# Capped attention on one core: split float32r scores, two banks for the value products, key sums and GpSimd's work in another order

## The chip, the cores and the metric

The kernel runs on 1 core of one Trainium2 chip. The metric is the time of one execution in microseconds (us). Before the change its median is 3451.16 us over 3 runs (3450.19 to 3454.64).

## What is computed

A two-layer model on 2 sequences of 1024 tokens with 128 features. The change touches only the attention of the second layer, cut here to what matters:

```python
q = x @ Wq; k, v = split(x @ Wkv)              # 16 heads of 64
q = q / |q| * (q_gamma + 1) * 8                # per head
k = k / |k| * (k_gamma + 1) * 8
sim = tanh(q . k / 50) * 50 * 64 ** -0.5       # all 1024 keys for each query
out = softmax(sim) @ v
return out @ Wo
```

## The kernel before

**Stages.** The program runs six stages one after the other: a norm, causal attention, six windowed layers, a second norm, the capped attention (`capped_attention`, from L1557) and the experts. The capped attention lasts from about 2508 to 3270 us of the profiled execution.

**Pairs, halves, slots.** It goes over 8 pairs of heads (g). A pair has two halves, one for each sequence, and a half has 8 slots (i, or p inside the half). A slot handles 512 queries against 256 keys for both heads e of the pair. Four slots make a unit: one block of 512 queries against all 1024 keys. So a half has two units (its slots 0 to 3 and 4 to 7).

**What a slot does.** PE makes the scores of the next slot (`scores`, L1633): for two key tiles k and two heads e one float32 product of 64 contracted rows and 512 columns into `psS`, which takes four banks and exists once. Head 0 lies in array rows 0 to 63, head 1 in rows 64 to 127. ACT takes the tanh from `psS` to `prob` (L1775), then the exp in place (L1778). PE multiplies `prob` with V into `psO` (`values`, L1644; head 1 in the upper 64 columns of the array), accumulating over the four slots of a unit. DVE adds the two key tiles of `prob` (`add_pair`, L1888): in the first slot of a unit straight into `acc`, in the other three into `pairs`. GpSimd (POOL) adds `pairs` to `acc` (`add_keys`, L1815). The next tanh waits until the pair before last has been added (`pair_done`), because `prob` has two buffers.

**The end of a unit.** DVE copies `psO` to `heads` (`unit_out`, L1877); the next unit's first value product waits for that copy, since `psO` is one bank. PE sums `acc` over partitions with a matrix of ones (`key_sums`, L1684), after the unit's three `add_keys`. DVE takes the reciprocal (L1893), POOL multiplies it with `heads` into `OT` (`divide`, L1807), PE multiplies by Wo (`project_out`, L1694), DVE adds that to x (`add_out`, L1898).

**Work for the next half.** Between these, PE projects queries and keys of the next half (`queries_keys`, L1657, four times), its values (`values_in`, L1665, twice) and transposes them after the norm (`transposes`, L1673, four times). DVE copies the projections to `qk` (L1852) and `V` (L1858); POOL squares (`squares`, L1787), DVE reduces and bounds (`norms`, L1869 and L1872), POOL takes the power -0.5 (`norms`, L1791) and scales (`normed`, L1800, called hat below); DVE moves the transposed heads to Q or K times a factor (`heads_out`, L1863). `norms(0)`, `squares(0)` and hat 0 are for the first four token tiles, number 1 for the other four.

**What sets the order.** Everything is written out by hand: each engine's loop is a fixed sequence and waits on semaphores. In one half PE's order is, slot by slot: scores of the next slot, a piece A, values, a piece B. A is: queries_keys, key_sums, queries_keys, values_in, transposes (K, 0), key_sums, transposes (K, 1), transposes (Q, 1). B is: queries_keys, queries_keys, values_in, project_out, none, transposes (Q, 0), none, project_out. These 14 pieces are the uses 0 to 13 of the half; they take the two banks of `psP` in turn, and each waits until the use before last has been read out (`pp_out`). A copy of the next pair's factors (L1920, DVE) stands at the start of half 1. POOL's order in a half: squares 0, norms 0, divide, add_keys 1, hat 0, squares 1, add_keys 2, norms 1, add_keys 3, hat 1, add_keys 5, divide, add_keys 6, add_keys 7. SP only loads weights of the next pair (L1610 and after), and its order is not touched.

**The opening.** The first half's Q and K are made by ACT (`first_heads`, L1760). The routing of the last stage is worked out by DVE in pieces during the opening and the first half.

Of the kernel before, what the change touches and what calls it, by code (L numbers as in the profile page):

```python
# [20 lines left out]
F32R = mybir.dt.float32r  # L21
# [4 lines left out]
P = 128  # L26
B, S, D = 2, 1024, 128
N = B * S
# [1528 lines left out]
def capped_attention(nc, m, d):  # L1557
# [11 lines left out]
    with ExitStack() as ctx:  # L1569
# [10 lines left out]
        Q = sb("Q", [P, N])  # L1580
        K = sb("K", [P, N])
# [7 lines left out]
        psO = ps("psO", [P, QW])  # L1589
        psP = ps("psP", [P, 2, BANK])  # L1590
        names = ("s_ps tanh_done exp_done pv_ps pair_done sum_done heads_done pp_ps pp_out sq_done "
                 "red_done ss_done rn_done hat_done ot_ready factor_done cleared rchain").split()
        (s_ps, tanh_done, exp_done, pv_ps, pair_done, sum_done, heads_done, pp_ps, pp_out, sq_done,
         red_done, ss_done, rn_done, hat_done, ot_ready, factor_done, cleared, rchain) = sems = [sem(name) for name in names]
# [26 lines left out]
        def _(pe):  # L1621
            def scores(g, i):
                b, qh, kp = i // HALF % B, i // KP % 2, i % KP
                pe.wait_ge(tanh_done, START + g * SLOTS + i)
                if i % HALF == 0:
                    pe.wait_ge(pp_out, use(g, i, 0) - 3)
                elif i % HALF == 2:
                    pe.wait_ge(pp_out, use(g, i, 0) - 1)
                for k in range(2):
                    keys = slice(b * S + (2 * kp + k) * P, b * S + (2 * kp + k + 1) * P)  # L1630
                    for e in range(2):
                        h = slice(64 * e, 64 * e + 64)
                        last = nc.tensor.matmul(psS[:, k, e, :], K[h, keys], Q[h, b * S + qh * QW:b * S + (qh + 1) * QW],  # L1633
                                                start=True, stop=True)
                last.then_inc(s_ps, 1)

            def values(g, i):
                b, kp = i // HALF, i % KP
                pe.wait_ge(exp_done, START + g * SLOTS + i + 1)
                if kp == 0:  # L1640
                    pe.wait_ge(heads_done, unit(g, i // KP))
                for k in range(2):
                    for e in range(2):
                        last = nc.tensor.matmul(psO[64 * e:64 * e + 64, :], V[:, b * TB + 2 * kp + k, 64 * e:64 * e + 64],  # L1644
                                                 prob[:, i % 2, k, e, :], start=kp == 0 and k == 0,
                                                stop=kp == KP - 1 and k == 1)
                last.then_inc(pv_ps, 1)
# [61 lines left out]
            for g in range(0, PAIRS):  # L1709
                for i in range(SLOTS):  # L1710
# [8 lines left out]
                    elif p == 1:  # L1719
                        key_sums(use(g, i, 2), 2, g, 2 * half)  # L1720
# [6 lines left out]
                    elif p == 5:  # L1727
                        key_sums(use(g, i, 9), 9, g, 2 * half + 1)
# [7 lines left out]
                    elif p == 1:  # L1736
                        queries_keys(use(g, i, 3), 3, b, 2)
# [4 lines left out]
                    elif p == 5:  # L1742
                        transposes(use(g, i, 10), 10, groups + 1, 0, 0)
# [6 lines left out]
        def _(act):  # L1750
# [8 lines left out]

            def first_heads(i):  # L1760
                for j, x in enumerate((1, 0)):
                    act.wait_ge(pp_ps, START + 7 + 2 * i + j)
                    nc.scalar.activation((Q, K)[x][:, i * CH:(i + 1) * CH], psP[:, j, :], ACT.Copy, scale=fac[:, x:x + 1])\  # L1763
                        .then_inc(pp_out, 1)

            act.wait_ge(factor_done, START + 2)
            first_heads(0)
            for g in range(0, PAIRS):
                for i in range(SLOTS):
                    if (g, i) == (0, 1):  # L1770
                        first_heads(1)
# [10 lines left out]
        def _(pool):  # L1782
# [41 lines left out]
            for g in range(0, PAIRS):  # L1824
                for half in range(B):
# [5 lines left out]
                    divide(use(g, i, 2), use(g, i, 0) - 1)  # L1831
                    add_keys(g, i + 1)
                    normed(b, 0, groups, use(g, i, 0) - 1)
                    squares(use(g, i, 5), b, 1, groups + 1)
                    add_keys(g, i + 2)
                    norms(1, groups + 1)
# [3 lines left out]
                    divide(use(g, i, 9), use(g, i, 8))  # L1840
# [5 lines left out]
        def _(dve):  # L1846
# [13 lines left out]
            def heads_out(n, u, b, i, x):  # L1860
                dve.wait_ge(pp_ps, n + 1)
                cols = slice(b * S + i * CH, b * S + (i + 1) * CH)
                v.tensor_scalar((Q, K)[x][:, cols], psP[:, u % 2, :], fac[:, x:x + 1], None, ALU.mult)\  # L1863
                    .then_inc(pp_out, 1)
# [9 lines left out]
            def unit_out(g, n):  # L1874
                dve.wait_ge(pv_ps, START + g * SLOTS + KP * (n + 1))
                dve.wait_ge(ot_ready, unit(g, n) + 1)
                v.tensor_copy(heads[:, :], psO[:, :]).then_inc(heads_done, 1)  # L1877
# [31 lines left out]
            norms(1, START + 1)  # L1909
            routing(nc, m, dve, chain, "compared")  # L1910
            dve.wait_ge(factor_done, START + 2)
            dve.wait_ge(pp_out, START + FIRST)
            for g in range(0, PAIRS):
                for half in range(B):
# [22 lines left out]
                    unit_out(g, 2 * half)  # L1937
# [14 lines left out]
                    unit_out(g, 2 * half + 1)  # L1952
                    add_out(use(g, i, 13), 13, 2 * half + 1)
            reciprocals(use(PAIRS, 0, 0), 0, PAIRS, 0)
# [330 lines left out]
```

## Time and profile before

| | |
|---|---|
| median of 3 runs | 3451.16 us (3450.19 to 3454.64) |
| profiled execution | 3455.23 us, its span 3453.4 us |
| granted clock, mean | 0.977 |
| busy share of the span | PE 89%, PEld 58%, DVE 73%, ACT 58%, POOL 71% |
| capped attention | about 762 us of the span |
| one pair of heads in it, steady | 89.2 us, one half 44.6 us |

PE is TensorE's matmuls, PEld its weight loads, DVE VectorE, ACT ScalarE, POOL GpSimd. A busy PE counts a matmul from its start to its modelled end, so the tail of one lies over the start of the next; the pace of PE is read from the starts. A line of the timeline gives start, duration, engine, line and operation, and in brackets the engine's idle time before it and what ended it.

### The profile page before, as it was taken

The numbers are of one execution on the slowest core, as the hardware profiler recorded it, in microseconds if no ns is written. First come the engines' busy times: TensorE is split into PE (matmuls) and PEld (weight loads), VectorE is DVE, ScalarE is ACT, GpSimd is POOL, SyncE is SP. The second block draws the span as 40 slices with busy tenths as digits, with TensorE's granted clock in tenths as the row PEclk, the third lists the DMA queues.
The fourth block names the chain that finished last, engine by engine and source line by source line (L and its number), as shares of the span: only waits on it lengthen the run. The fifth ranks groups of instructions, "written<-read, shape, count | busy, mean of one in ns | idle before, by whom it ended". The sixth has DMA issues, their size and how long they took to land. (4 is left out here: it accounts for less than half of the span.)

```text
span 3453.4 us, 93397 instructions
## 1 busy us (share of the span) xinstructions
PE 3084.5 (89%) x39684; PEld 1998.1 (58%) x39684; DVE 2514.4 (73%) x3458; ACT 2011.8 (58%) x3086; POOL 2451.2 (71%) x1630
## 2 busy tenths in 40 slices
PE   7999988978989899988898898999679999999899
PEld 3444444457767677776776676777434444444387
DVE  5666666657787787777778777777467777777677
ACT  4555555536666666666666666666346666666522
POOL 5444444469999998999889899998257777777600
PEclk8999999999999999999999999999889999999999
DMA  1000000022223222222322322222100000000001
GB/s 63 6 6 6 6 6 6 6 57 81 61 68 90 63 62 67 82 62 70 89 61 60 89 64 59 73 61 61 29 8 4 4 4 4 4 4 1 3 21 29
DMA packets 88955, 138.27 MB, mean 40 GB/s; under 512 B 19808, under 2 KB 36064, under 8 KB 87776
## 3 DMA queue, kind: packets, MB, share of 16 engines
q1 hardware_dynamic: 88544, 132.31, 14.2%
q8 instruction: 317, 5.19, 0.6%
q14 instruction: 94, 0.77, 0.1%
HBM read 30.53 MB, written 1.05 MB: 9 GB/s over the span
## 5 line engine op out<-in xcount | busy, mean ns | idle before, releaser
L1311 POOL TENSOR_TENSOR b_rn<-b_ss,minus_half 128x16 f32<-128x16 f32 x192 | 562.3, 2928 | 6.1
L510 POOL TENSOR_TENSOR a_prob<-a_prob,a_scale 128x1024 f32<-128x1024 f32 (+1 forms) x192 | 278.5, 1468 | 387.7 <-DVE a_scale L577 206.3
L1299 POOL TENSOR_TENSOR b_t<-b_t 128x1024 f32<-128x1024 f32 x192 | 456.8, 2379 | 125.4 <-DVE b_t L1152 123.5
L1775 ACT ACTIVATE c_prob<-c_psS 128x2048 f32<-128x2048 f32 x128 | 240.3, 1878 | 237.4 <-DVE c_pairs L1888 130.8
L1316 POOL TENSOR_TENSOR b_hat<-b_t,b_rn 128x1024 f32<-128x1024 f32 x192 | 365.7, 1905 | 13.7
L1815 POOL TENSOR_TENSOR c_acc<-c_acc,c_pairs 128x1024 f32<-128x1024 f32 x96 | 228.1, 2376 | 84.1 <-DVE c_pairs L1888 84.1
L446 ACT ACTIVATE a_prob<-a_psS,a_nmax 128x512 f32<-128x512 f32 (+3 forms) x384 | 219.8, 581 | 113.8 <-DVE a_nmax L551 112.5
L829 PE MATMUL b_psC<-ident,b_hat 128*128 128x128 f32 x1536 | 231.5, 282 | 58.5 <-ACT b_hid L1057 23.5
L1633 PE MATMUL c_psS<-c_Q,c_K 64*128 64x512 f32 x1032 | 261.8, 626 | 1.3 <-ACT c_Q L1763 0.8
L551 DVE TENSOR_REDUCE a_nmax<-a_psS 128x2 f32<-128x1024 f32 (+1 forms) x193 | 183.0, 948 | 105.1 <-PE a_psS L319 82.2
L1644 PE MATMUL c_psO<-c_prob,c_V 128*64 128x512 f32 x1024 | 246.8, 601 | 11.6 <-DVE c_heads L1877 11.6
L1778 ACT ACTIVATE c_prob<-c_prob 128x2048 f32<-128x2048 f32 x128 | 244.7, 1912 | 4.1
L829 PEld LDWEIGHTS b_psC<-ident,b_hat 128*128 128x128 f32 x1536 | 170.3, 142 | 125.8 <-issue 99.7
L1159 DVE TENSOR_REDUCE b_ss<-x 128x16 f32<-128x1024 f32 x192 | 232.0, 1208 | 10.6 <-ACT x L992 10.6
L1165 DVE TENSOR_REDUCE b_mx<-b_psD 128x16 f32<-128x1024 f32 x96 | 117.4, 1223 | 126.5 <-PE b_psD L851 125.8
L331 PE MATMUL a_psT<-ident,a_prob 128*128 128x128 f32 x1182 | 173.4, 281 | 39.4 <-ACT a_probT L427 28.4
L958 PE MATMUL b_psC<-xnT,b_wo 128*128 128x128 f32 x1536 | 203.2, 287 | 5.8 <-issue 4.9
L1001 ACT ACTIVATE b_prob<-b_prob 128x1024 f32<-128x1024 f32 x96 | 101.6, 1058 | 181.4 <-DVE b_prob L1169 181.2
L958 PEld LDWEIGHTS b_psC<-xnT,b_wo 128*128 128x128 f32 x1536 | 187.9, 197 | 26.5 <-issue 19.0
L851 PE MATMUL b_psD<-b_KT,b_QT 64*32 64x64 f32 x12288 | 159.4, 227 | 38.5 <-issue 38.5
L83 PE MATMUL b_psA<-b_w_hi,b_xs_hi 128*128 128x512 f32 x384 | 183.3, 477 | 9.8 <-DVE b_t L1152 6.8
L1149 DVE TENSOR_TENSOR b_t<-b_psB,rot 128x1024 f32<-128x1024 f32 x96 | 117.6, 1225 | 99.4 <-ACT x L992 97.8
(254 smaller groups left out, 7868.8 us busy)
## 6 DMA issues: line engine op xcount, KB each, us to landing
b_win<-b_v SPq DMA_DIRECT2D x576, 128.0 KB
b_win<-b_v SPq DMA_DIRECT2D x384, 64.0 KB
b_w_raw<-in_b_wqkv SPq DMA_DIRECT2D x5, 1536.0 KB, 7.8
b_wo<-in_b_wo SPq DMA_DIRECT2D x6, 512.0 KB, 3.4
e_w_gu<-in_e_gate_up SPq DMA_DIRECT2D x18, 128.0 KB, 2.0
b_w<-in_b_w SPq DMA_DIRECT2D x6, 341.0 KB, 3.3
a_wb<-in_a_wqkv SPq DMA_DIRECT2D x9, 192.0 KB, 2.3
a_wa<-in_a_wqkv SPq DMA_DIRECT2D x9, 192.0 KB, 2.3
```

Of the source, the lines that this page charges most:

```text
L510: nc.gpsimd.tensor_tensor(prob[:, i % 4, :, c * CH:c * CH + n], prob[:, i % 4, :, c * CH:c * CH + n], spread(scale[:, i % 2, c, :], 2, n), ...
L829: last = nc.tensor.transpose(dst[:, j * P:(j + 1) * P], src(j), m.ident[:, :])
L958: mm = nc.tensor.matmul(dst[:, 0:P], wo[:, hp, :], OT[:, hp, :], start=hp == 0, stop=hp == PAIRS - 1)
L1159: nc.vector.tensor_reduce(ss[:, x, :], sq[:, x, :].rearrange("p (h f) -> p h f", f=DH), AX.X, ALU.add)\
L1299: nc.gpsimd.tensor_tensor(t1[:, x, :], t1[:, x, :], t2[:, x, :], ALU.add).then_inc(pchain, 1)
L1311: nc.gpsimd.tensor_tensor(rn[:, x, :], ss[:, x, :], m.minus_half[:, 0:H], ALU.pow).then_inc(pchain, 1)
L1316: nc.gpsimd.tensor_tensor(hat[:, u, 1 - x, :].rearrange("p (hp e f) -> p e hp f", e=2, f=DH), t1[:, x, :].rearrange("p (e hp f) -> p e hp ...
L1633: last = nc.tensor.matmul(psS[:, k, e, :], K[h, keys], Q[h, b * S + qh * QW:b * S + (qh + 1) * QW], start=True, stop=True)
L1644: last = nc.tensor.matmul(psO[64 * e:64 * e + 64, :], V[:, b * TB + 2 * kp + k, 64 * e:64 * e + 64], prob[:, i % 2, k, e, :], start=kp == ...
L1775: nc.scalar.activation(prob[:, i % 2, :, :, :], psS[:, :, :, :], ACT.Tanh, scale=1.0 / SOFTCLAMP)\
L1778: nc.scalar.activation(prob[:, i % 2, :, :, :], prob[:, i % 2, :, :, :], ACT.Exp, scale=SOFTCLAMP * DH ** -0.5).then_inc(exp_done, 1)
L1815: nc.gpsimd.tensor_tensor(a, a, pairs[:, i % 2, :, :], ALU.add).then_inc(sum_done, 1)
```

## The change

It does this, all inside `capped_attention`:

- Q and K are held as two float32r parts each (`Q_hi`, `Q_lo`, `K_hi`, `K_lo`), and the scores are three products (hi hi, lo hi, hi lo) in place of one in float32. A slot then has 12 score products in place of 4.
- `heads_out` writes the upper part with a scaling from PSUM, waits for it (`upper_done`), and writes the lower part with a second instruction that reads PSUM and the upper part.
- `psO` gets a second bank; units take them in turn. The first value product of a unit waits for the copy of the unit before last. DVE's `unit_out` moves from right after a unit's last slot to one slot later or more.
- The first `key_sums` of a half moves from piece A of slot 1 to piece B, the queries_keys that stood there to piece A; the second moves from A of slot 5 to B, the transposes (Q, 0) from B to A. DVE's reads follow, and DVE's `norms(0)` now comes behind the unit's copy and the third queries_keys.
- POOL's order becomes: squares 0, norms 0, divide, add_keys 1, squares 1, hat 0, norms 1, add_keys 2, add_keys 3, hat 1, add_keys 5, divide, add_keys 6, add_keys 7.
- In the opening DVE makes the first Q and K ahead of the long comparison of the routing; ACT's `first_heads` goes.
- The first scores of a half wait for one use less (`- 4` for `- 3`), because the queries they need are now use 9 and not use 10.

```diff
-        Q = sb("Q", [P, N])
-        K = sb("K", [P, N])
+        Q_hi = sb("Q_hi", [P, N], F32R)
+        Q_lo = sb("Q_lo", [P, N], F32R)
+        K_hi = sb("K_hi", [P, N], F32R)
+        K_lo = sb("K_lo", [P, N], F32R)
...
-        psO = ps("psO", [P, QW])
+        psO = ps("psO", [P, 2, QW])
...
                 if i % HALF == 0:
-                    pe.wait_ge(pp_out, use(g, i, 0) - 3)
+                    pe.wait_ge(pp_out, use(g, i, 0) - 4)
...
-                    for e in range(2):
-                        h = slice(64 * e, 64 * e + 64)
-                        last = nc.tensor.matmul(psS[:, k, e, :], K[h, keys], Q[h, b * S + qh * QW:b * S + (qh + 1) * QW],
-                                                start=True, stop=True)
+                    queries = slice(b * S + qh * QW, b * S + (qh + 1) * QW)
+                    for x, (keys_part, queries_part) in enumerate(((K_hi, Q_hi), (K_lo, Q_hi), (K_hi, Q_lo))):
+                        for e in range(2):
+                            h = slice(64 * e, 64 * e + 64)
+                            last = nc.tensor.matmul(psS[:, k, e, :], keys_part[h, keys], queries_part[h, queries],
+                                                    start=x == 0, stop=x == 2)
...
-                if kp == 0:
-                    pe.wait_ge(heads_done, unit(g, i // KP))
+                if kp == 0 and g * UNITS + i // KP > 1:
+                    pe.wait_ge(heads_done, unit(g, i // KP) - 1)
...
                     elif p == 1:
-                        key_sums(use(g, i, 2), 2, g, 2 * half)
+                        queries_keys(use(g, i, 2), 2, b, 2)
...
                     elif p == 5:
-                        key_sums(use(g, i, 9), 9, g, 2 * half + 1)
+                        transposes(use(g, i, 9), 9, groups + 1, 0, 0)
...
                     elif p == 1:
-                        queries_keys(use(g, i, 3), 3, b, 2)
+                        key_sums(use(g, i, 3), 3, g, 2 * half)
...
                     elif p == 5:
-                        transposes(use(g, i, 10), 10, groups + 1, 0, 0)
+                        key_sums(use(g, i, 10), 10, g, 2 * half + 1)
...
-            act.wait_ge(factor_done, START + 2)
-            first_heads(0)
...
-                    divide(use(g, i, 2), use(g, i, 0) - 1)
+                    divide(use(g, i, 3), use(g, i, 0) - 1)
                     add_keys(g, i + 1)
+                    squares(use(g, i, 5), b, 1, groups + 1)
                     normed(b, 0, groups, use(g, i, 0) - 1)
-                    squares(use(g, i, 5), b, 1, groups + 1)
+                    norms(1, groups + 1)
                     add_keys(g, i + 2)
-                    norms(1, groups + 1)
                     add_keys(g, i + 3)
                     normed(b, 1, groups + 1, use(g, i, 0) - 1)
                     add_keys(g, i + 5)
-                    divide(use(g, i, 9), use(g, i, 8))
+                    divide(use(g, i, 10), use(g, i, 8))
...
-                v.tensor_scalar((Q, K)[x][:, cols], psP[:, u % 2, :], fac[:, x:x + 1], None, ALU.mult)\
-                    .then_inc(pp_out, 1)
+                v.tensor_scalar((Q_hi, K_hi)[x][:, cols], psP[:, u % 2, :], fac[:, x:x + 1], None, ALU.mult)\
+                    .then_inc(upper_done, 1)
+                uppers[0] += 1
+                dve.wait_ge(upper_done, START + uppers[0])
+                v.scalar_tensor_tensor(out=(Q_lo, K_lo)[x][:, cols], in0=psP[:, u % 2, :], scalar=fac[:, x:x + 1],
+                                       in1=(Q_hi, K_hi)[x][:, cols], op0=ALU.mult, op1=ALU.subtract).then_inc(pp_out, 1)
...
                     queries_keys(use(g, i, 1), 1, b, 1)
+                    if (g, half) != (0, 0):
+                        unit_out(g - 1 + half, 3 - 2 * half)
+                    queries_keys(use(g, i, 2), 2, b, 2)
                     norms(0, groups)
-                    reciprocals(use(g, i, 2), 2, g, 2 * half)
                     add_pair(g, i + 1)
+                    reciprocals(use(g, i, 3), 3, g, 2 * half)
...
-                    queries_keys(use(g, i, 3), 3, b, 2)
                     queries_keys(use(g, i, 4), 4, b, 3)
...
                     add_pair(g, i + 3)
-                    unit_out(g, 2 * half)
                     add_out(use(g, i, 7), 7, 2 * half)
...
                     add_pair(g, i + 4)
+                    unit_out(g, 2 * half)
...
-                    reciprocals(use(g, i, 9), 9, g, 2 * half + 1)
+                    heads_out(use(g, i, 9), 9, b, 0, 0)
                     add_pair(g, i + 5)
-                    heads_out(use(g, i, 10), 10, b, 0, 0)
+                    reciprocals(use(g, i, 10), 10, g, 2 * half + 1)
                     heads_out(use(g, i, 11), 11, b, 1, 1)
```

## Rows read from the trace of the kernel before

**Rows 1.** Busy time by engine in one pair, mid-stage: us, PE, PEld, DVE, ACT, POOL, clock.

```profile
2711.00:2803.00 92.00, 88.97 (x416) 38.12 (x414) 69.67 (x58) 62.93 (x34) 68.23 (x29) 1.00 0.01 3
```

**Rows 2.** PE in time over half 1 of pair 2: start us, us, engine, line, [idle].

```profile
2767.94 1.99 PE L1633 MATMUL c_psS<-c_Q,c_K 64*128 64x512 f32 x8
...
2772.78 1.13 PE L1657 MATMUL c_psP<-c_w,xbT 128*128 128x256 f32 x4
...
2773.84 1.99 PE L1633 MATMUL c_psS<-c_Q,c_K 64*128 64x512 f32 x8
...
2775.76 1.08 PE L1684 MATMUL c_psP<-c_acc,ones 128*64 128x512 f32 x4
...
2794.80 1.94 PE L1644 MATMUL c_psO<-c_prob,c_V 128*64 128x512 f32 x8 [0.78 <-DVE c_heads L1877]
...
2799.40 1.08 PE L1684 MATMUL c_psP<-c_acc,ones 128*64 128x512 f32 x4 [0.75 <-POOL c_acc L1815]
...
2800.28 1.92 PE L1644 MATMUL c_psO<-c_prob,c_V 128*64 128x512 f32 x8
...
2802.12 0.66 PE L1673 MATMUL c_psP<-ident,c_hat 128*128 128x128 f32 x4
...
2802.71 1.99 PE L1633 MATMUL c_psS<-c_Q,c_K 64*128 64x512 f32 x8
...
2811.45 1.16 PE L1694 MATMUL c_psP<-c_wo,c_OT 128*128 128x128 f32 x8
...
2812.54 1.99 PE L1633 MATMUL c_psS<-c_Q,c_K 64*128 64x512 f32 x8
```

**Rows 3.** DVE in time, same half.

```profile
2777.99 3.35 DVE L1893 RECIPROCAL c_rec<-c_psP 128x512 f32<-128x512 f32 x1
...
2781.26 1.16 DVE L1888 TENSOR_TENSOR c_pairs<-c_prob 128x1024 f32<-128x1024 f32 x1
...
2783.53 3.44 DVE L1888 TENSOR_TENSOR c_pairs<-c_prob 128x1024 f32<-128x1024 f32 x1
...
2794.57 0.67 DVE L1898 TENSOR_TENSOR x<-x,c_psP 128x512 f32<-128x512 f32 x1
...
2795.17 0.74 DVE L1863 TENSOR_SCALAR c_K<-c_psP,c_fac 128x512 f32<-128x512 f32 x1
```

**Rows 4.** POOL in time, same half.

```profile
2774.72 1.89 POOL L1787 TENSOR_TENSOR c_sq<-c_qk 128x1024 f32<-128x1024 f32 x1 [3.86 <-DVE c_qk L1852]
...
2778.16 2.91 POOL L1791 TENSOR_TENSOR c_rn<-c_ss,minus_half 128x16 f32<-128x16 f32 x1 [1.54 <-DVE c_ss L1872]
...
2781.42 2.13 POOL L1807 TENSOR_TENSOR c_OT<-c_heads,c_rec 128x512 f32<-128x512 f32 x1 [0.35 <-DVE c_rec L1893]
...
2783.51 2.37 POOL L1815 TENSOR_TENSOR c_acc<-c_acc,c_pairs 128x1024 f32<-128x1024 f32 x1
...
2793.00 3.82 POOL L1791 TENSOR_TENSOR c_rn<-c_ss,minus_half 128x16 f32<-128x16 f32 x1
...
2796.79 2.46 POOL L1815 TENSOR_TENSOR c_acc<-c_acc,c_pairs 128x1024 f32<-128x1024 f32 x1
...
2799.22 1.90 POOL L1800 TENSOR_TENSOR c_hat<-c_qk,c_rn 128x1024 f32<-128x1024 f32 x1
```

**Rows 5.** PE in time, experts stage: parts in float32r, 128 rows, 512 columns.

```profile
3445.65 0.39 PE L84 MATMUL e_psG<-e_x_hi,e_w_lo 128*128 128x512 f32 x1
...
3445.88 0.40 PE L85 MATMUL e_psG<-e_x_lo,e_w_hi 128*128 128x512 f32 x1
```

**Rows 6.** PE by line and form, first stage: float32 products of 512 columns, two records each.

```profile
L355 PE MATMUL a_psM<-xnT,a_wa 128*128 128x512 f32 x64 | 32.8, 594 | 0.0
```

**Rows 7.** Costliest groups of the page: tanh of one slot.

```profile
L1775 ACT ACTIVATE c_prob<-c_psS 128x2048 f32<-128x2048 f32 x128 | 240.3, 1878 | 237.4 <-DVE c_pairs L1888 130.8
```

**Rows 8.** Opening of the stage, ACT and POOL in time.

```profile
2527.96 1.88 ACT L1775 ACTIVATE c_prob<-c_psS 128x2048 f32<-128x2048 f32 x1 [3.89 <-PE c_psS L1633]
...
2528.71 4.55 POOL L1800 TENSOR_TENSOR c_hat<-c_qk,c_rn 128x1024 f32<-128x1024 f32 x1
```

More of the change, by code:

```diff
@@ L1588, in capped_attention @@
         psS = ps("psS", [P, 2, 2, QW])
-        psO = ps("psO", [P, QW])
+        psO = ps("psO", [P, 2, QW])
         psP = ps("psP", [P, 2, BANK])
         names = ("s_ps tanh_done exp_done pv_ps pair_done sum_done heads_done pp_ps pp_out sq_done "
-                 "red_done ss_done rn_done hat_done ot_ready factor_done cleared rchain").split()
+                 "red_done ss_done rn_done hat_done ot_ready upper_done factor_done cleared rchain").split()
         (s_ps, tanh_done, exp_done, pv_ps, pair_done, sum_done, heads_done, pp_ps, pp_out, sq_done,
-         red_done, ss_done, rn_done, hat_done, ot_ready, factor_done, cleared, rchain) = sems = [sem(name) for name in names]
+         red_done, ss_done, rn_done, hat_done, ot_ready, upper_done, factor_done, cleared, rchain) = sems = [sem(name) for name in names]
         g_in, w_in, wo_in = m.g_in, m.w_in, m.c_wo_in
@@ L1639, in values @@
                 pe.wait_ge(exp_done, START + g * SLOTS + i + 1)
-                if kp == 0:
-                    pe.wait_ge(heads_done, unit(g, i // KP))
+                if kp == 0 and g * UNITS + i // KP > 1:
+                    pe.wait_ge(heads_done, unit(g, i // KP) - 1)
                 for k in range(2):
                     for e in range(2):
-                        last = nc.tensor.matmul(psO[64 * e:64 * e + 64, :], V[:, b * TB + 2 * kp + k, 64 * e:64 * e + 64],
+                        last = nc.tensor.matmul(psO[64 * e:64 * e + 64, i // KP % 2, :], V[:, b * TB + 2 * kp + k, 64 * e:64 * e + 64],
                                                  prob[:, i % 2, k, e, :], start=kp == 0 and k == 0,
@@ L1758, in _ @@
                     .then_inc(pp_out, 1)
[L1760 to L1763, printed above, removed]
-                        .then_inc(pp_out, 1)
-            act.wait_ge(factor_done, START + 2)
-            first_heads(0)
             for g in range(0, PAIRS):
                 for i in range(SLOTS):
-                    if (g, i) == (0, 1):
-                        first_heads(1)
                     act.wait_ge(s_ps, START + g * SLOTS + i + 1)
@@ L1862, in heads_out @@
                 cols = slice(b * S + i * CH, b * S + (i + 1) * CH)
-                v.tensor_scalar((Q, K)[x][:, cols], psP[:, u % 2, :], fac[:, x:x + 1], None, ALU.mult)\
-                    .then_inc(pp_out, 1)
+                v.tensor_scalar((Q_hi, K_hi)[x][:, cols], psP[:, u % 2, :], fac[:, x:x + 1], None, ALU.mult)\
[4 more added lines that the diff above has]
+                                       in1=(Q_hi, K_hi)[x][:, cols], op0=ALU.mult, op1=ALU.subtract).then_inc(pp_out, 1)
+            uppers = [0]
             def norms(i, groups):
@@ L1876, in unit_out @@
                 dve.wait_ge(ot_ready, unit(g, n) + 1)
-                v.tensor_copy(heads[:, :], psO[:, :]).then_inc(heads_done, 1)
+                v.tensor_copy(heads[:, :], psO[:, n % 2, :]).then_inc(heads_done, 1)
             def add_pair(g, i):
@@ L1909, in _ @@
             norms(1, START + 1)
+            dve.wait_ge(factor_done, START + 2)
+            dve.wait_ge(pp_out, START + 6)
+            for i in range(2):
+                for j, x in enumerate((1, 0)):
+                    heads_out(START + 6 + 2 * i + j, j, 0, i, x)
             routing(nc, m, dve, chain, "compared")
-            dve.wait_ge(factor_done, START + 2)
-            dve.wait_ge(pp_out, START + FIRST)
             for g in range(0, PAIRS):
@@ L1951, in _ @@
                     add_pair(g, i + 7)
-                    unit_out(g, 2 * half + 1)
                     add_out(use(g, i, 13), 13, 2 * half + 1)
+            unit_out(PAIRS - 1, 3)
             reciprocals(use(PAIRS, 0, 0), 0, PAIRS, 0)
```

## The prediction

> **What bounds the kernel now.** I read the busy time of the engines mid-stage first. In 92 us PE is busy 88.97, DVE 69.67, POOL 68.23, ACT 62.93, at full clock [rows 1]. PE is near its limit and three engines stand at two thirds to three quarters, so the next question is where PE stops. PE in time answers it: a half lasts from 2767.94 to 2812.54, 44.60 us, and PE is idle twice in it, 0.78 before the value products of slot 4 (for DVE's copy to `heads`) and 0.75 before the second key sums (for POOL's `acc`) [rows 2]. PE's blocks lie end to end elsewhere; from their starts a score block takes 1.92, a value block 1.84, a queries_keys 1.06, key sums 0.88, transposes 0.59, a project_out 1.09 (a values_in, also 8 records of 128 columns, the same) [rows 2]. Eight of each of the first two, four queries_keys, two key sums, four transposes and four of the last kind are 42.8; with the two waits 44.3, so the list is nearly complete.
>
> Then POOL in time, because one wait is on POOL. Below, every time is counted from the first score block of the half (2767.94). The first squares start at 6.78, when DVE has read out the second queries_keys; the first power starts at 10.22; the first divide ends at 15.61; the first add_keys ends at 17.94; the third ends at 31.31, and the key sums that wait for it start at 31.46 [rows 4, 2]. From 13.4 on POOL has no gap. So the half is set by a chain over DVE and POOL (6.78 to 31.46), and after it by PE's blocks (31.46 to 44.60, 13.14 us). PE's speed before 31.46 counts only up to the squares.
>
> **Scores in parts.** Removed: 4 float32 products a slot; added: 12 in float32r. A float32 product of 512 columns takes 32.8 / 32 = 1.02, one of its two records 0.59, so a pass takes 0.43 [rows 6]. Four products in 1.92 are four such steps and 0.20 of ramp (the two heads run side by side in their halves of the array) [rows 2]. In float32r 512 columns take 0.23 from start to start [rows 5]. If the heads still run side by side, a block is 6 x 0.23 + 0.20 = 1.58, 0.34 less. No row shows float32r in 64 array rows; its two ends are 1.58 and 12 x 0.23 + 0.20 = 2.96. I take 1.58: the float32 block of the same shape, same places and same banks is paired, and that is the nearest row.
>
> PE's blocks of a half then sum to 42.8 - 8 x 0.34 = 40.1. That is the floor of a half if nothing makes PE wait.
>
> **The split on DVE.** Four `heads_out` a half get a second instruction. The nearest rows are a PSUM read with an SBUF operand, 0.67, and the scaling itself, 0.74 [rows 3]; I take 0.74, and 0.09 for waiting on the upper part without overlap: 0.83, 3.3 us a half (2.7 to 4). It isn't a loss of its own while DVE has 11 us free a half, but it moves what stands behind it.
>
> **Two banks for `psO`.** The 0.78 goes. It counts nothing by itself, since PE would only have waited longer at the key sums.
>
> **Later key sums, and the new POOL order.** I followed one half. A rule of this trace is needed for it: an add of `pairs` that DVE begins at 2783.53 takes 3.44, though such an add takes 1.16; POOL's add_keys had begun at 2783.51 and ended at 2785.88, 1.07 before it [rows 3, 4]. So when two instructions with two SBUF operands meet, the later one waits out the earlier one. The same way round, the divide of 2.13 met the add that ended at 2782.42, and is 1.13 by itself; the power of 3.82 is one of 2.91 that met an add [rows 3, 4]. Reads of PSUM don't meet it (0.67 beside the power) [rows 3, 4].
>
> PE: second queries_keys 4.49; third 7.14 (it had stood behind); key sums 10.07 in place of 7.82; S5, that is the scores made in slot 4, 22.2; transposes 23.8.
> DVE and POOL: squares 0 from 6.43 to 8.32. DVE now copies the unit's heads and the third queries_keys first, so the reduce starts at 8.95, and the bound is ready at 10.37. DVE's add 1 goes ahead to 11.48. The key sums are ready at 11.2, the reciprocal (3.35 [rows 3]) ends at 14.8, where it had ended at 13.40: the later key sums cost 1.4 here. Divide to 16.0; DVE's add 2 was waiting and goes first to 17.1; add_keys 1 to 19.45; squares 1 to 21.3; reduce to 22.6; hat 0 to 23.2 (1.90 [rows 4]); bound 23.3; DVE's add 3 to 24.4; power to 27.15 (3.82); DVE's add 4 ends at 27.65; add_keys 2 to 30.0 and 3 to 32.35.
>
> So the second key sums start at 32.4, 0.9 later than before. PE had wanted them at 30.4 and waits 2. Behind them now stand: 0.88, S7 1.58, transposes 0.59, values 1.84, S8 1.58, transposes 0.59, values 1.84, project_out 1.09, 10.0 us. That is 13.14 less one value block and one transposes (2.43, they now lie ahead of the key sums) less two score gains (0.68). The end would be at 42.4.
>
> One new wait follows. ACT's tanh of slot 8 waits for DVE's add 6, and DVE has ahead of it add 5 (released by add_keys 3, and behind hat 1: to 35.35), the reciprocal (to 38.65), a split heads_out (to 40.1) and add 6 itself (to 41.2). The tanh of 1.88 [rows 7] ends at 43.1, and PE's next score block waits for it, 0.7. I get 43.15 for a half, 1.45 less. ACT has no other part in it: tanh and exp of a slot take 3.8 and PE's shortest slot 4.0.
>
> Queues passed: `unit_out` waits for value products that PE finished two or more blocks before, and the buffer `heads` is free by then; add_keys 7 of the half before ends at 3.9, ahead of the key sums at 10.07. SP's queue isn't passed, its loads have most of a pair.
>
> **The opening.** The first scores now wait for four instructions of DVE in place of two of ACT. The first tanh stood at 2527.96 after 3.89 of waiting [rows 8]; it comes up to 4 later. Against it, hat 1 of the opening took 4.55 beside DVE's comparisons, and 1.90 without them [rows 8, 4]; the first half has eight shorter score blocks (2.7) as well. Ends: 4 lost, 7 gained. I take 3 gained, and no change of the tail, whose key sums wait for the last add_keys at 47 us after the half's start in either.
>
> **The sum.** 15 halves x 1.45 = 21.8, and 3: 24.8 us. On the profiled execution (span 3453.4, time 3455.2) that gives 3430.4. The median of the runs lies 4.1 under that execution: 3426.3, rounded to 3427, or -0.7%.
>
> **The rivals.**
> (a) The chain is shorter than I think. Adds of DVE that go first cost it 1.1 (add 2), 1.0 (add 3) and 0.5 (add 4), and the tanh at the end 0.7. If two or three of these fall out, a half is 41 to 42; the floor is 40.1 (4.5 x 15 and the opening: 3380). For it: DVE goes first only where it asks first. Result 3387 to 3417, chance 20%.
> (b) The chain is longer: one or two more adds of DVE go ahead of POOL in it, 1.1 each. The half is 43.9 to 45.0, the chain pays back what the blocks gain. Result 3438 to 3458, chance 17%.
> (c) Slower: the two heads of a float32r product don't run side by side. The place is `scores`, the price 1.04 a block; PE's sum is 42.8 + 8.3 = 51.1, above the chain, and PE alone sets the half. (51.1 - 44.6) x 16 = 104: 3555. It decides from a score block of about 2.2 on. Against it are the paired float32 blocks; for it, only that no row shows the case. 7%.
> (d) The loads of the weights aren't hidden. The experts' rows show 0.23 from start to start, each with a load of its own, so there they are [rows 5]. If half of the ramp of 0.20 came back at each step, a block would be 2.18: 0.6 more until the squares' input is read out and until the key sums, 1.2 behind it, a half of 45.0, 3457. 5%.
> The Trainium skill, "TensorE: Matmul & The Clock Gate", section "The mechanism", says that a weight load overlaps matmuls in flight only when the row group differs. Each part of one head uses the row group of the part before it, so that page gives (d); the experts' rows speak against it, since all of theirs share the full set of rows.
> (e) DVE becomes the bound: its 34.8 us a half [rows 1], 3.3 of split and three more adds that wait out an add_keys (2.3 each, 6.9) come to 45.0, and with gaps that it can't fill to 46: 3473, 5%. It decides from 43.15 busy on.
> (f) The clock falls more often than before, because PE is idle longer at the key sums. Full clock was granted with waits of 0.78 [rows 1, 2]; here it is 2 in a half. 1%.
>
> **How the numbers follow.** My forecast, a half of 42.5 to 43.9, gives 3417 to 3440: 45%. With (a) 20, (b) 17, (c) 7, (d) 5, (e) 5, (f) 1 that is 100. A measurement of this kernel can tell about 0.2% (7 us) from no change. Faster by more than that, under 3444.3: 45 + 20 + 6 of (b) = 71. Within it: 10 of (b), 3 of (d) = 13. Slower: 7 + 2 + 5 + 1 + 1 = 16. The range goes from 3390 (the lowest 1% of (a) left out) to 3452; outside are (c), (d), (e), (f), 1 of (b) and of (a), 20%.
>
> **What the profile after would show.** Score blocks of 12 records from start to next start in 1.58 (2.96 is (c), 2.18 is (d)). No PE idle on `heads`. PE idle of about 2 before the second key sums, put down to `c_acc`; if it is under 1 and the half is under 42, (a) is right. The reciprocal of the first key sums ending 14.8 after the half's start, the third add_keys 32.35. A wait of ACT for `c_pairs` and of PE for ACT of some 0.7 at the turn of a half. DVE busy 76 in 92. It would be wrong in sign with the split of the scores alone, by (c); in size most easily with the order in which DVE and POOL meet.

## The result and the profile after

The changed kernel takes 3432.52 us (3427.27 to 3434.70, 4 runs), the kernel before 3451.22 (3450.19 to 3454.64, 4 runs beside them). The ratio is 0.9944, 95% interval 0.9928 to 0.9960: 18.7 us or 0.5% faster. The profiled execution took 3434.7 us, its span is 3432.9, 20.5 less than that of before.

The same windows as in [rows 1], then one half of the usual kind and one long one (us, busy PE, PEld, DVE, ACT, POOL, clock, DMA share, GB/s):

```profile
2711.00:2803.00 92.00, 87.05 (x504) 45.31 (x500) 76.33 (x73) 64.30 (x35) 69.83 (x30) 1.00 0.01 4
2715.64:2758.61 42.97, 40.66 (x234) 21.06 (x234) 34.51 (x33) 30.09 (x17) 33.11 (x15) 1.00 0.02 7
2930.49:2974.58 44.09, 42.13 (x233) 22.01 (x233) 36.62 (x34) 31.21 (x17) 33.50 (x15) 0.96 0.00 1
```

DVE went from 69.67 to 76.33, PE from 88.97 to 87.05. Of the 14 halves after the first, 10 take 42.97 us (42.95 to 43.01) and 4 take 44.06 to 44.12 at a clock of 0.96 (the ninth and tenth, the thirteenth and fourteenth); before, all took 44.60. Below, times in brackets count from the half's first score block, here 2715.64.

PE in time, the second part of that half, as [rows 2]:

```profile
2748.01 1.08 PE L1688 MATMUL c_psP<-c_acc,ones 128*64 128x512 f32 x4 [1.90 <-POOL c_acc L1808]
2749.01 0.50 PE L1637 MATMUL c_psS<-c_Q_hi,c_K_hi 64*128 64x512 f32 x2
2749.35 0.39 PE L1637 MATMUL c_psS<-c_Q_hi,c_K_lo 64*128 64x512 f32 x2
2749.58 0.39 PE L1637 MATMUL c_psS<-c_Q_lo,c_K_hi 64*128 64x512 f32 x2
2749.81 0.40 PE L1637 MATMUL c_psS<-c_Q_hi,c_K_hi 64*128 64x512 f32 x2
...
2750.61 0.66 PE L1677 MATMUL c_psP<-ident,c_hat 128*128 128x128 f32 x4
...
2757.10 1.16 PE L1698 MATMUL c_psP<-c_wo,c_OT 128*128 128x128 f32 x8
2758.61 0.50 PE L1637 MATMUL c_psS<-c_Q_hi,c_K_hi 64*128 64x512 f32 x2 [0.34 <-ACT c_prob L1768]
```

Each pair of heads is one step of 0.23, and the block of 12 records takes 2750.61 - 2749.01 = 1.60 to the next start. The loads are recorded under the products. At the start of the half, where the first pair of products runs from 2715.64 to 2716.14, the load of the second pair is:

```profile
2715.74 0.19 PEld L1637 LDWEIGHTS c_psS<-c_Q_hi,c_K_lo 64*128 64x128 f32 x2
```

The idle time on `heads` is gone from the list of waits; the one on `c_acc` is 1.90 where it was 0.75.

DVE and POOL in time, the same half, as [rows 3] and [rows 4]:

```profile
2727.04 3.35 DVE L1892 RECIPROCAL c_rec<-c_psP 128x512 f32<-128x512 f32 x1
...
2740.47 0.74 DVE L1856 TENSOR_SCALAR c_K_hi<-c_psP,c_fac 128x512 fp32r<-128x512 f32 x1
2741.24 0.75 DVE L1860 SCALAR_TENSOR_TENSOR c_K_lo<-c_psP,c_fac,c_K_hi 128x512 fp32r<-128x512 f32 x1
2741.91 1.22 DVE L1887 TENSOR_TENSOR c_acc<-c_prob 128x1024 f32<-128x1024 f32 x1
...
2747.96 2.84 DVE L1887 TENSOR_TENSOR c_pairs<-c_prob 128x1024 f32<-128x1024 f32 x1 [2.15 <-POOL c_acc L1808]
...
2755.34 1.22 DVE L1887 TENSOR_TENSOR c_pairs<-c_prob 128x1024 f32<-128x1024 f32 x1
```

```profile
2726.07 3.82 POOL L1784 TENSOR_TENSOR c_rn<-c_ss,minus_half 128x16 f32<-128x16 f32 x1 [2.08 <-DVE c_ss L1871]
2730.47 1.28 POOL L1800 TENSOR_TENSOR c_OT<-c_heads,c_rec 128x512 f32<-128x512 f32 x1 [0.58 <-DVE c_rec L1892]
2731.71 3.37 POOL L1808 TENSOR_TENSOR c_acc<-c_acc,c_pairs 128x1024 f32<-128x1024 f32 x1
2735.02 1.91 POOL L1780 TENSOR_TENSOR c_sq<-c_qk 128x1024 f32<-128x1024 f32 x1
2736.87 1.92 POOL L1793 TENSOR_TENSOR c_hat<-c_qk,c_rn 128x1024 f32<-128x1024 f32 x1
2738.90 3.82 POOL L1784 TENSOR_TENSOR c_rn<-c_ss,minus_half 128x16 f32<-128x16 f32 x1
2742.69 5.17 POOL L1808 TENSOR_TENSOR c_acc<-c_acc,c_pairs 128x1024 f32<-128x1024 f32 x2
```

POOL starts its power at 10.43, ends the divide at 16.11, the first add_keys at 19.44 (3.37 where [rows 4] has 2.37 for one alone), the third at 2747.86 - 2715.64 = 32.22. DVE's add 6 is the row at 2755.34; it ends at 40.92, and ACT's tanh of slot 8 waits for it:

```profile
2756.68 1.88 ACT L1768 ACTIVATE c_prob<-c_psS 128x2048 f32<-128x2048 f32 x1 [1.93 <-DVE c_pairs L1887]
```

### The profile page after: what moved, and what is told of

It reads as the page before. It is cut to its first block and busy times, and to the rows that moved or that the text cites. A ratio compares the mean times of both kernels' runs of the same rounds, so it can differ in the third digit from the quotient of the medians.

```text
span 3432.9 us, 94495 instructions
## 1 busy us (share of the span) xinstructions
PE 3050.9 (89%) x40200; PEld 2045.7 (60%) x40200; DVE 2542.3 (74%) x3530; ACT 2005.9 (58%) x3082; POOL 2438.9 (71%) x1631
## 5 line engine op out<-in xcount | busy, mean ns | idle before, releaser
L1808 POOL TENSOR_TENSOR c_acc<-c_acc,c_pairs 128x1024 f32<-128x1024 f32 x96 | 246.9, 2572 | 61.2 <-DVE c_pairs L1887 58.9
L1887 DVE TENSOR_TENSOR c_pairs<-c_prob 128x1024 f32<-128x1024 f32 x96 | 166.1, 1730 | 32.3 <-POOL c_acc L1808 32.3
```

The source lines that it names most:

```text
L1808: nc.gpsimd.tensor_tensor(a, a, pairs[:, i % 2, :, :], ALU.add).then_inc(sum_done, 1)
```

## The experiments

All but three of these kernels were run once, so their single times carry no interval; the three others have the number of their runs beside them. The kernel before took 3445.2 us beside the first eight told of here and 3444.08 (median of 9) beside the last four, on another chip; my forecasts of times, all but those of the kernel with four moves, start from the result's 3432 beside 3451, so they lie some 6 us high. In the profiled executions of these twelve kernels the stage opens anywhere from 2493.7 to 2502.1 us, though no edit touches what lies ahead of it. So a difference of a few us between single times decides nothing, and the length of the halves, which at full clock repeats to 0.1, does. "The half" is the steady half from score block to score block, mid-stage. My theory is the sum of the prediction: a chain over DVE and POOL up to the second key sums, then PE's blocks. The rivals are that the blocks alone or the order alone did it, and that the clock has a part.

**The new order with scores in one float32 product.** DVE keeps its second instruction, `psO` its two banks and the opening its new form, so this isn't the order strictly alone.

```diff
-                    for x, (keys_part, queries_part) in enumerate(((K_hi, Q_hi), (K_lo, Q_hi), (K_hi, Q_lo))):
...
+                    for e in range(2):
+                        h = slice(64 * e, 64 * e + 64)
+                        last = nc.tensor.matmul(psS[:, k, e, :], K_hi[h, keys], Q_hi[h, queries], start=True, stop=True)
```

> The changed kernel with the scores as one float32 product again, DVE's second instruction kept (its lower part is written and not used). Theory: the chain over DVE and POOL to the second key sums sets the half, so of the 0.34 us a block only three blocks count (one ahead of the squares, two behind the key sums), and half of that is covered by ACT's wait at the end of the half: a steady half of 43.4 to 44.0 against 42.97, a time of 3439 to 3449. Rival: PE's sum sets the half and all eight blocks count: 45.7, 3473.

3440.49; the half is 44.49 to 44.59, above my 43.4 to 44.0. I had counted too few score blocks on the path. POOL in time, the second and third add_keys in one row (they end 33.51 after the half's start, 32.22 in the changed kernel):

```profile
2735.38 5.83 POOL L1806 TENSOR_TENSOR c_acc<-c_acc,c_pairs 128x1024 f32<-128x1024 f32 x2
```

Two score blocks stand ahead of DVE's third queries_keys, behind which its bound comes: 11.02 in place of 10.35. And DVE's add 4 stands behind a heads_out whose transposes come 1.65 later, five blocks; it ends at 28.79 in place of 27.49, and add_keys 2 waits it out (5.83 for the two adds, 5.17 in the changed kernel). So the key sums come 1.29 later, two slower blocks behind them are 0.68, and PE's wait for ACT at the end, 0.42 by the starts, goes: 42.97 + 1.29 + 0.68 - 0.42 = 44.5. The new order with the old products is worth next to nothing (44.60 before). DVE's second instructions take a part of what it could give: they cost 0.34 in the changed kernel (below), and this order without them wasn't run.

**The parts alone: order, banks of `psO` and waits of before.** The new opening stays.

```diff
-        psO = ps("psO", [P, 2, QW])
+        psO = ps("psO", [P, 1, QW])
...
-                        queries_keys(use(g, i, 2), 2, b, 2)
+                        key_sums(use(g, i, 2), 2, g, 2 * half)
...
```

> Only the parts of the scores (with DVE's second instruction and the new opening), every order and the single bank of psO as in the kernel before. Theory: the chain is that of before, so three blocks count (1.0 us), and DVE's second instructions take back some of it: a half of 43.6 to 44.6 against 44.60 before, 3439 to 3452. Rival: the parts alone carry the gain, eight blocks: 42 or less, 3420.

3452.47, where I had 3439 to 3452 and a half of 43.6 to 44.6; 12 halves of 44.7, two of 46.15. PE in time:

```profile
2742.76 1.94 PE L1648 MATMUL c_psO<-c_prob,c_V 128*64 128x512 f32 x8 [1.55 <-DVE c_heads L1876]
...
2748.14 1.08 PE L1688 MATMUL c_psP<-c_acc,ones 128*64 128x512 f32 x4 [1.85 <-POOL c_acc L1808]
```

PE's two waits were 1.53 together [rows 2] and are now 3.40; two new ones stand beside them, 0.51 for DVE's reciprocal and 0.17 for ACT's tanh. Faster blocks before a wait only lengthen it. And the key sums start 31.96 after the half's start, 0.5 later than before: DVE's add 4 comes 0.5 later behind the longer heads_out, and the third add_keys, which meets it, takes 3.25 in place of 2.46. The split alone gains nothing.

**No lower part on DVE.** The second and third product read the upper parts again, so PE's work is the same and the lower parts are left out of the scores.

```diff
-                v.scalar_tensor_tensor(out=(Q_lo, K_lo)[x][:, cols], in0=psP[:, u % 2, :], scalar=fac[:, x:x + 1],
-                                       in1=(Q_hi, K_hi)[x][:, cols], op0=ALU.mult, op1=ALU.subtract).then_inc(pp_out, 1)
```

> The changed kernel without DVE's second instruction of heads_out; the scores take the upper parts three times, so PE's work is the same and the lower parts are left out of the computation. Theory: DVE's add 4 comes 0.8 earlier, the chain to the key sums loses 0.5, and the wait of PE for the tanh at the turn of a half (0.55) goes: a half of 41.9 to 42.3, 3417 to 3423. Rival: DVE has room and the second instruction is hidden: 42.97 as before, 3427 to 3434.

3410.53; every half 42.63, above the 41.9 to 42.3 that I had: the third add_keys ends at 31.95, and the tanh of slot 8 still waits, since DVE's add 6 now meets POOL's divide and ends at 40.60. The 3.3 us of DVE's second instructions cost the half 0.34. The wait before the key sums is 1.61 in place of 1.90, and no half is long.

**The second key sums back in piece A of slot 5.** The first stay where they are.

```diff
-                        transposes(use(g, i, 9), 9, groups + 1, 0, 0)
+                        key_sums(use(g, i, 9), 9, g, 2 * half + 1)
...
-                        key_sums(use(g, i, 10), 10, g, 2 * half + 1)
+                        transposes(use(g, i, 10), 10, groups + 1, 0, 0)
```

> The changed kernel with the second key sums of a half back in piece A of slot 5 and the transposes behind the values. Theory: the key sums wait for the same third add_keys at 32.3 us after the half's start, and a value block and a transposes now stand behind them: a half of 44.6 to 44.9, 3457 to 3462. Rival: the gain came from the blocks and the place doesn't matter: 43.0 to 43.3.

3484.88 where I had 3457 to 3462; halves of 46.13 to 47.76 where I had 44.6 to 44.9. The wait grows by 2.43, the value block and the transposes that stood ahead of it, as I had it. The rest is what follows the wait:

```profile
2751.53 1.98 PE L1688 MATMUL c_psP<-c_acc,ones 128*64 128x512 f32 x4 [4.33 <-POOL c_acc L1808]
...
2753.26 3.66 PE L1648 MATMUL c_psO<-c_prob,c_V 128*64 128x512 f32 x8
```

The same two blocks take 1.08 and 1.94 at full clock. Here the granted clock behind the wait is 0.50 (the last figure but two), the lower level of 1.2 GHz, and all 14 halves have a mean of 0.93 to 0.96:

```profile
2751.50:2756.00 4.50, 4.47 (x12) 1.38 (x12) 2.46 (x1) 0.00 (x0) 1.74 (x1) 0.50 0.00 0
```

That pointed to the long halves of the changed kernel, where the steps behind the 1.90 are 0.43 to 0.46 in place of 0.23:

```profile
2962.86 1.08 PE L1688 MATMUL c_psP<-c_acc,ones 128*64 128x512 f32 x4 [1.90 <-POOL c_acc L1808]
2963.87 0.67 PE L1637 MATMUL c_psS<-c_Q_hi,c_K_hi 64*128 64x512 f32 x2
2964.33 0.63 PE L1637 MATMUL c_psS<-c_Q_hi,c_K_lo 64*128 64x512 f32 x2
2964.76 0.63 PE L1637 MATMUL c_psS<-c_Q_lo,c_K_hi 64*128 64x512 f32 x2
```

**The wait filled.** Four products whose result nobody reads, ahead of the second key sums.

```diff
+                        pe.wait_ge(heads_done, unit(g, 2 * half) + 1)
+                        for k in range(2):
+                            for e in range(2):
+                                nc.tensor.matmul(psO[64 * e:64 * e + 64, 0, :], m.ones[:, 0:64], m.xrT[:, 0:QW],
+                                                 start=True, stop=True)
```

> The changed kernel with four float32 products of 512 columns, whose result nobody reads, in PE's wait of 1.9 before the second key sums (into the psO bank that has been read out). Theory: the halves of 44.1 in the profile come from a lowered clock behind that wait; with the wait filled all halves are within 0.1 of 42.97, and the times lie at or under the lowest of the changed kernel. Rival: they come from something else, and some halves of 44.1 stay; or the fill delays the key sums and all halves grow.

3418.78 (3415.47 to 3421.27, 6 runs), ratio 0.9928 (0.9914 to 0.9941); every half 42.98 to 43.02 at a clock of 1.00. The key sums start at 32.38, as in the changed kernel (32.37); only the idle time ahead of them is gone:

```profile
2735.23 1.89 PE L1750 MATMUL c_psO<-xbT,ones 128*64 128x512 f32 x8
...
2737.32 1.08 PE L1688 MATMUL c_psP<-c_acc,ones 128*64 128x512 f32 x4 [0.20 <-POOL c_acc L1813]
```

So the idle time is what the clock falls after, and the mechanism of (f) is shown: with work whose result nobody reads in the wait, none of the 14 halves is long, where 4 of 14 and, in the repeat, 5 of 14 were. The profiled stage takes 738.2 us in place of 741.4 and 743.1. The intervals of the ratios (this one and 0.9931 to 0.9964 for the repeat) overlap, so it is the halves that show it and not the times.

**The first key sums back in piece A of slot 1.** DVE's reciprocal then comes before its third queries_keys.

```diff
-                        queries_keys(use(g, i, 2), 2, b, 2)
+                        key_sums(use(g, i, 2), 2, g, 2 * half)
...
-                        key_sums(use(g, i, 3), 3, g, 2 * half)
+                        queries_keys(use(g, i, 3), 3, b, 2)
```

> The changed kernel with the first key sums of a half back in piece A of slot 1 (and DVE's reciprocal ahead of add 1 as before). Theory: the reciprocal ends 1.4 earlier, GpSimd's divide waits less, and the third add_keys ends 0.5 to 1 earlier: a half of 42.0 to 42.6, 3411 to 3421. Rival: the later place is what lets PE run on, and going back costs: 43.3 or more.

3415.52; every half 42.65, but the first 58.04 in place of 51.41. The reciprocal ends at 13.07 in place of 14.75, the third add_keys at 31.91, 0.31 earlier. The later first key sums cost the steady half 0.3. Most of the 1.7 at the reciprocal is given back by meetings behind it (here a divide of 2.13 and squares of 2.89, 1.28 and 1.91 in the changed kernel). No half is long with this wait, 1.12. In the first half DVE reads out the third queries_keys only behind a piece of the routing, 11.1 after PE began it (1.0 in the changed kernel), and PE is idle 3.05 and 3.13 where it was 1.24 and 2.26; some blocks also stand at the lower clock there. This first half costs more (6.6) than the 14 steady ones gain (0.32 each).

**GpSimd's order of before** (squares 1 behind hat 0, the second power behind add_keys 2).

```diff
-                    squares(use(g, i, 5), b, 1, groups + 1)
                     normed(b, 0, groups, use(g, i, 0) - 1)
-                    norms(1, groups + 1)
+                    squares(use(g, i, 5), b, 1, groups + 1)
                     add_keys(g, i + 2)
+                    norms(1, groups + 1)
```

> The changed kernel with GpSimd's order of before (hat 0 ahead of squares 1, add_keys 2 ahead of norms 1). Theory: the third add_keys ends within 0.5 of 32.2, but squares 1 and with it DVE's reduce, bound and add 3 come 2 later, so the tanh of slot 5 and the value products of slot 5 come some 2 later and the key sums behind them: a half of 43.4 to 44.2 against 42.97, 3434 to 3446. Rival: the order among the same instructions changes nothing, 42.9 to 43.1.

3435.06; the half 44.3. The third add_keys ends at 32.07, even 0.15 earlier. But the squares come one hat later, and behind them DVE's reduce, its add 3 and ACT's tanh of slot 5. PE no longer waits before the key sums, but 2.39 for that tanh, and 13 of the 14 halves take 44.2 to 44.4 at a clock of 0.96; one takes 42.80 at full clock:

```profile
2734.69 0.79 PE L1637 MATMUL c_psS<-c_Q_hi,c_K_hi 64*128 64x512 f32 x2 [2.39 <-ACT c_prob L1768]
2735.28 0.63 PE L1637 MATMUL c_psS<-c_Q_hi,c_K_lo 64*128 64x512 f32 x2
...
2737.55 0.86 PE L1677 MATMUL c_psP<-ident,c_hat 128*128 128x128 f32 x4
```

This block takes 2.86 in place of 1.59 and the transposes behind it 0.79 in place of 0.58: that is the 1.5 by which such a half is longer than the one at full clock. GpSimd's new order shortens PE's wait and spares the clock; it doesn't shorten the chain.

**DVE's norms ahead of its third queries_keys, POOL's first add_keys ahead of the divide.** The test of (a).

```diff
-                    divide(use(g, i, 3), use(g, i, 0) - 1)
                     add_keys(g, i + 1)
+                    divide(use(g, i, 3), use(g, i, 0) - 1)
...
-                    queries_keys(use(g, i, 2), 2, b, 2)
                     norms(0, groups)
+                    queries_keys(use(g, i, 2), 2, b, 2)
```

> The changed kernel with two pairs of instructions exchanged: DVE's norms 0 ahead of the third read-out of queries and keys, and GpSimd's add_keys 1 ahead of the divide. Theory: the power starts 0.6 earlier and doesn't meet add 1, GpSimd no longer stands by for the reciprocal, and the third add_keys ends near 30.0, before PE comes for it at 30.4; PE's own sum then sets the half, with the wait for the tanh at its end: 40.8 to 41.4, 3398 to 3407. Rival: GpSimd's chain isn't what sets the half: 42.9 to 43.1.

3396.79; every half 41.66 to 41.71, third add_keys at 30.95, wait 0.74. The half is above my 40.8 to 41.4, though the single time lies just under my 3398 to 3407. DVE's add 4 still asked first and the second add_keys waited for it (two adds in 5.70, 4.9 apart from that).

**Squares on ScalarE**, behind the exp of slots 1 and 3, in place of POOL's two; the rest as in the changed kernel.

```diff
-                    squares(use(g, i, 2), b, 0, groups)
...
+                        nc.scalar.activation(sq[:, :, :], qk[:, tiles, :], ACT.Square).then_inc(sq_done, 1)
```

> The changed kernel with the squares of the loop made by ScalarE, behind the exp of slots 1 and 3 of a half, in place of GpSimd. Theory: the chain to the second key sums loses the 1.9 of squares 1 less what DVE's add 4 then meets: third add_keys at 30 to 31.1 in place of 32.2, a half of 41.0 to 41.9. Rival: ScalarE's tanh comes later by the time of the squares and PE waits for that: 43 or more.

3399.05; the half 41.66 to 41.70 as well, the third add_keys at 30.96 and again two adds in 5.70. Two quite different edits end at the same meeting of DVE's add 4 and POOL's second add_keys.

**DVE's add 6 ahead of its third heads_out**, beside the two moves.

```diff
-                    heads_out(use(g, i, 11), 11, b, 1, 1)
                     add_pair(g, i + 6)
+                    heads_out(use(g, i, 11), 11, b, 1, 1)
```

> The kernel with add_keys 1 and norms 0 early, and DVE's add 6 ahead of the heads_out of use 11 as well. Theory: PE's wait for the tanh at the turn of a half (0.55 in the changed kernel) hangs on add 6; with it early that wait goes and nothing else moves: 41.1 to 41.2 against 41.69. Rival: the wait hangs on the scores or on the transposes of use 12, 41.6 to 41.7.

3394.10; the half 41.27, 0.42 less (I had 41.1 to 41.2): the wait at the turn is gone. I had put that wait at 0.55; it was 0.42.

**A fourth move**: DVE's add 4 right behind add 3, where POOL is in its power; the three above stay.

```diff
                     add_pair(g, i + 3)
+                    add_pair(g, i + 4)
                     add_out(use(g, i, 7), 7, 2 * half)
...
-                    add_pair(g, i + 4)
```

> The kernel of the run before with DVE's add 4 moved to right behind add 3, where DVE stands idle, so that it doesn't meet add_keys 2. Theory: the third add_keys ends at 30.0, before PE comes for it at 30.3, no wait is left in the half but those of single blocks, and PE's sum sets it: 40.3 to 40.7, 3376 to 3386 on the chip of the other runs, ratio 0.980 to 0.983. Rival: another chain lies right under the one removed, and the half stays at 41.1.

3386.98 (3381.41 to 3391.74, 4 runs), ratio 0.9838 (0.9819 to 0.9857), 57 us less than before and 38 less than the changed kernel beside it (in the profiled executions the stage takes 699.5 in place of 743.1). Every half is 40.47 to 40.50, where the sum of PE's blocks was put at 40.1. The half's window, PE in time, POOL in time:

```profile
2696.93:2737.43 40.50, 40.50 (x235) 21.05 (x234) 33.96 (x33) 30.35 (x17) 32.69 (x15) 1.00 0.03 7
```

```profile
2725.35 1.94 PE L1648 MATMUL c_psO<-c_prob,c_V 128*64 128x512 f32 x8
2727.24 1.08 PE L1688 MATMUL c_psP<-c_acc,ones 128*64 128x512 f32 x4
```

```profile
2709.70 2.37 POOL L1808 TENSOR_TENSOR c_acc<-c_acc,c_pairs 128x1024 f32<-128x1024 f32 x1
2712.03 1.28 POOL L1800 TENSOR_TENSOR c_OT<-c_heads,c_rec 128x512 f32<-128x512 f32 x1
...
2722.19 4.90 POOL L1808 TENSOR_TENSOR c_acc<-c_acc,c_pairs 128x1024 f32<-128x1024 f32 x2
```

No bracket stands behind the key sums: no wait of PE is recorded in the half any more, and its blocks set it. The two adds take 4.90 where they took 5.70. But the chain lies level with PE: the third add_keys ends at 30.16 and the key sums start at 30.31, and the same 0.15 stands between the two where PE does wait (32.22 and 32.37 in the changed kernel). By these figures faster blocks on PE would only bring that wait back.

**The changed kernel again**, unaltered, beside these:

> The changed kernel unaltered, beside the others of this series on one chip. Halves of 42.97, of which some stand at 44.1 where the clock fell; a ratio to the kernel before of 0.993 to 0.996.

3424.97 (3422.43 to 3427.58, 5 runs), ratio 0.9948 (0.9931 to 0.9964); 9 halves of 42.97, 5 of 44.07 (the sixth and seventh, the tenth and eleventh, the fourteenth). This profiled stage opens at 2502.06, where that of the result opened at 2510.67.

## Why the prediction was right, and where it was off

The forecast was 3427 and its own interval 3417 to 3440; 3432.5 came. Sign, cause and size hold (18.7 us gained, 24 forecast).

- *Scores in parts.* 1.58 taken, 1.58 to 1.60 measured. The heads run side by side, so (c) falls; each of the 12 products has its own load and the steps are 0.23, so (d) falls. The Trainium skill, "TensorE: Matmul & The Clock Gate", "The mechanism", says that loads overlap only when the row group differs; taken by the letter that is not what these rows show. The same section of the Trainium skill also lets a load go ahead into a background weight buffer, which would fit them; the prediction didn't weigh that.
- *The chain.* Predicted and measured, after the half's start: bound 10.37 and 10.35, add 1 11.48 both, reciprocal 14.8 and 14.75, divide 16.0 and 16.11, add_keys 1 19.45 and 19.44, hat 0 23.2 and 23.15, power 27.15 and 27.08, add_keys 3 32.35 and 32.22. The rule of meetings carried this: DVE's add of 2.84 and POOL's of 3.37 show it both ways round. The Trainium skill, "SBUF — State Buffer", "SBUF: two separate sides", describes it as a lock on a shared pair of ports, taken for a whole instruction by whichever engine is first; these rows agree. POOL's power of 16 columns doesn't fit it, since DVE's add pays nothing beside it (last section). (a) and (b) were meetings fewer or more; neither came in the changed kernel, and the last edits show what fewer are worth.
- *The end.* 10.0 behind the key sums and 0.7 for the tanh; measured 42.97 - 32.37 = 10.6 with 0.34 of it reported as waiting and 0.42 by the starts (the last project_out takes 1.51 to the next block, 1.09 without a wait). The half: 43.15 and 42.97.
- *DVE.* 76 busy in 92 forecast, 76.33 measured. (e) is out.
- *The opening.* The first tanh was to come up to 4 later and came 3.1 later, counted from the stage's first product; hat 1 takes 1.90 in place of 4.55, as said. From that product to the first steady half it is 81.2 before and 76.1 after, 5.1 gained where 3 was taken: 2.3 up to the second score block and 2.9 in the rest of the first half (54.27 and 51.41).
- *The step that was off* is (f), "The clock falls more often than before", which had 1%. I had predicted the 2 us of idle time myself and read from [rows 1, 2] only that 0.78 is harmless. The clock fell in 4 of 14 halves (5 of 14 in the repeat), 1.1 each, 4.5 us; the filled wait shows the cause. 1% was far too little. It should have been a term with bounds, zero to 16 x 1.1.

The terms, counted from the stage's first product (2508.38 before, 2510.67 after) to the first of the experts (3273.50 and 3252.07): the stage takes 741.4 us in place of 765.1, 23.7 less against 24.8 forecast. The opening with the first half gives 5.1, ten halves 16.3, four long ones 0.5 each, 2.1, and the last half with the tail 0.3. For that last half the sum had counted a full 1.45, although it said itself that the last key sums wait for the last add_keys at 47 in either kernel (they start at 47.6 and 47.1).

So that the sum came near is in part luck. Two gains were forecast too small, that of the chain by 0.18 a half (2.5 over 14 halves) and that of the opening by 2.1. Against them stand the clock, put at nothing, with 4.5, and the last half, put 1.2 too high. The span is only 20.5 less, since the stage opens 2.3 later and what follows it takes 0.9 longer. No edit touches either; the same kernel opened the stage 8.6 earlier in the repeat, so this is how executions vary.

Three figures of the prediction don't follow from its own rule, without weight for the outcome: 3426.3 rounds to 3426, and by the sum a half of 42 is 3409 and not 3417, one of 43.9 is 3438 and not 3440.

Open is what the second bank of `psO` and the new opening are worth each by itself, and what the new order gives without DVE's second instructions; none of them was tried.

## What to carry to other kernels

A change that makes the bounding engine faster gains only if the wait behind it moves too: the parts in the old order gave nothing (44.7 against 44.6), the new order with the old products 0.1 at most, both together 1.63 us a half. Write the chain over the other engines out with times, including who asks first where two engines exclude each other; then move the instruction that asks first to where the other engine is in work that doesn't collide (four moves here were worth 38 us without taking away an operation). If a wait stays and the matmul clock falls behind it, fill it or shorten it.

## What the runs showed of the hardware beyond that

- PE's longest wait in a half and the halves in which the clock fell behind it, by kernel: 4.3 us, in all 14; 2.4, in 13 of 14; 1.90 in 4 or 5 of 14; 1.86 (with one of 1.55 before it) in 2 of 14; 1.6, 1.4, 1.1, 0.7 and 0.2, and the two of 0.78 and 0.75 of before, in none. The same wait of 1.90 was followed by either level, mostly in two halves running. What else decides isn't shown.
- Beside POOL's power of 16 columns DVE's adds pay nothing, even when they start after it: in the kernel with four moves the power runs from 2718.39 to 2722.21, and DVE's add 4 starts at 2719.36 and takes 1.24. The power itself takes 3.82 in place of 2.91 if an add is running when it starts. Beside an add_keys the same add takes up to 3.44 [rows 3]. That is why add 4 belongs there.
- Reading PSUM with one SBUF operand into float32r takes 0.75, no more than the plain scaling, 0.74; the wait between the two shows as 0.03.
